# TensorE loads its down-weight columns into registers in groups instead of one per expert tile

## The chip, the cores and the metric

The kernel runs on one core of a Trainium2 chip. The metric is the device time of one execution in microseconds (us); the number that counts is the median of several executions. The trace comes from one further execution under the hardware profiler.

## The reference

Two blocks follow each other, each with a residual sum and a layer norm: a gated delta-rule attention over `x` of shape (16, 512, 128), with 16 heads of 8 channels, and a feed-forward layer with 8 experts of which each token uses the one with the largest router logit. What the change touches is the second block:

```python
routing_indices = jnp.argmax(router_logits, axis=-1)
for e in range(E):                                  # E = 8 experts
    xe = jnp.where(mask_e, hidden_states, 0.0)
    g = einsum('sbh,ih->sbi', xe, gate_w[e])        # 128 -> 352
    u = einsum('sbh,ih->sbi', xe, up_w[e])          # 128 -> 352
    ye = einsum('sbi,hi->sbh', silu(g) * u, down_w[e])   # 352 -> 128
    out = out + jnp.where(mask_e, ye, 0.0)
```

All is float32.

## The kernel before

**Two stages.** The first runs the attention. The 512 steps are cut into 16 windows of 32 steps, each window into 8 chain blocks of 4 steps. VectorE carries the recurrence from block to block; ScalarE copies the state out (`keep`), GpSimd multiplies it with the queries (`q_prod`), TensorE sums those products (`y_chunks`, `late_chunks`), and the layer norm, the transposition (`turn`) and the router (`router`) of each window follow one or two windows later. The second stage runs the experts: the 8192 tokens are sorted by expert into a DRAM array, so that each of 71 tiles of 128 rows belongs to one expert. The first part, 17 tiles (`TA`), is made from the tokens of six windows and starts while the last windows are still being finished; the second part, 54 tiles, needs the count of all tokens.

**Register values.** Which expert a tile has is known only on the chip. VectorE works out two small tables: `table_a` for the 17 tiles (14 steps, `s_table_a`; step 13 writes `expert_at[0]`) and `table_b` for the 54 (step 9 writes `expert_at[1]`). The DMA queue of SyncE (SP) reads the row and the expert of each tile, four values in one load (`row_and_expert`), and copies the gate and up weights of the expert into a tile buffer. TensorE reads the down weights in place: at each tile it loads one value from `expert_at`, multiplies it by 128 and uses it as the column of `down_we` (line 434, used in line 440).

**Order on TensorE.** Each engine has one instruction stream in program order; semaphores tie the streams together. In `expert_pe(step)` TensorE transposes the rows of tile `step+3` (line 419), multiplies gate and up weights for tile `step+2` (line 427, 12 matmul instructions), loads the register of tile `step` (line 434), and multiplies the down weights for that tile (line 440, 6 matmul instructions). In the last window of the first stage (`b.last` in `pe_body`, p is the window before the last) its stream is: ... `attention(p)`, `late_chunks("y1", 4, 6)`, `late_chunks("y1_6", 6, 7)` (line 756), `turn(p)` (line 713), `router(p)` (line 722). ScalarE has in its stream, in this order: `keep` of block 6, `x1_turned(p)` (line 964, waits for `turn(p)`), `keep` of block 7 (lines 897 and 901), `router_logits(p)`. After that the `b.tail` stream begins: TensorE `late_chunks("y1_7", 7, 8)` (needs GpSimd's `q_prod` of block 7, which needs the `keep` of block 7), `y_deltas` (line 661, needs VectorE's `y_prod`, line 1461, which needs the same `keep`), `y_sums` (line 745), and then expert steps -3 to 5 interleaved with the residual, attention, turn, router and count steps of the last window.

**Second part.** `finish_pe` runs steps 6 to 70. SP's `finish_sync` waits for `table_b`, fills the region ends, and loads weights and rows of the 54 tiles; TensorE waits for the rows of tile 17 at step 14.

Of the kernel before, what the change touches and what calls it, by code (L numbers as in the profile page):

```python
# [29 lines left out]
ALU = mybir.AluOpType  # L30
# [3 lines left out]
P = 128  # L34
# [8 lines left out]
E, I = 8, 352  # L43
# [3 lines left out]
NF = NT + E - 1  # L47
WA = 6
TA = -(-(WA * TW * P - E * (P - 1)) // P)
# [13 lines left out]
def block_kernel(nc, t):  # L63
    ctx = ExitStack()
    with ctx:
# [42 lines left out]
        coef, expert_f = sb("coef", [1, E]), sb("expert_f", [1, NF - TA])  # L108
# [71 lines left out]
        att.close()  # L180
        gate_up_we = sb("gate_up_we", [P, E, 2, I])
        down_we = sb("down_we", [P, IC, E, D])
        NR, NX, NV, NG, NH, NO = 32, 4, 24, 6, 3, 12
        PE_TAIL, ACT_TAIL, DVE_TAIL = 6, 4, 6
        w_tile = [sb(f"w_tile{n}", [P, I + IC * P]) for n in range(NG)]
        xs_t = [sb(f"xs_t{n}", [P, P]) for n in range(NX)]
# [53 lines left out]
        def table_a(eng, k):  # L240

            v = nc.vector
            at = 64
            counts, shifted, whole, ends = (side[0:1, at + n * E:at + (n + 1) * E] for n in range(4))
            past = side[0:1, at + 4 * E:at + 4 * E + TA * E].rearrange("p (s e) -> p s e", e=E)
            row, expert_ps = (side[0:1, at + 4 * E + TA * (E + n):at + 4 * E + TA * (E + n + 1)] for n in range(2))
            over_s = lambda x: x.unsqueeze(1).to_broadcast([1, TA, E])
            steps = iota_t[:, 0:TA].unsqueeze(2).to_broadcast([1, TA, E])
            if k:
                eng.wait_ge(s_table_a, k)  # L250
            else:
                eng.wait_ge(s_iota, 16)
            if k == 0:
                ins = v.tensor_copy(counts, end_of(WA)[0:1, :])
            if k == 1:
                ins = v.tensor_tensor(tiles_i[:, :], counts, region_at[0:1, :], ALU.subtract)
            if k == 2:
                ins = v.tensor_scalar(shifted.bitcast(I32), tiles_i[:, :], P.bit_length() - 1, None, ALU.logical_shift_right)
            if k == 3:
                ins = v.tensor_copy(whole, shifted.bitcast(I32))  # L260
            if k == 4:
                ins = v.tensor_tensor_scan(ends, ones[0:1, 0:E], whole, 0.0, ALU.mult, ALU.add)
            if k == 5:
                ins = v.tensor_tensor(past, over_s(ends), steps, ALU.is_le)
            if k == 6:
                ins = v.tensor_reduce(expert_f[:, 0:TA], past, AX, ALU.add)
            if k == 7:
                ins = v.tensor_reduce(expert_ps, past, AX, ALU.add)
            if k == 8:
                ins = v.tensor_scalar(coef[:, :], whole, -float(P), float(REGION), ALU.mult, ALU.add)  # L270
            if k == 9:
                ins = v.tensor_tensor(past, past, over_s(coef[:, :]), ALU.mult)
            if k == 10:
                ins = v.tensor_reduce(row, past, AX, ALU.add)
            if k == 11:
                ins = v.scalar_tensor_tensor(row, iota_t[:, 0:TA], float(P), row, ALU.mult, ALU.add)
            if k == 12:
                ins = v.scalar_tensor_tensor(row_expert[0][:, 0:TA], row, float(E), expert_f[:, 0:TA], ALU.mult, ALU.add)
            if k == 13:
                ins = v.tensor_copy(expert_at[0][:, 0:TA], expert_ps)  # L280
            if k == 14:
                ins = v.tensor_scalar(capped[:, 1:E + 1], ends, float(TA), None, ALU.min)
            if k == 15:
                ins = v.tensor_tensor(done_a[:, 0:E], capped[:, 1:E + 1], capped[:, 0:E], ALU.subtract)
            ins.then_inc(s_table_a, 1)

        def table_b(eng, first, last):

            v, SB = nc.vector, NF - TA
            past = side[0:1, 0:SB * E].rearrange("p (s e) -> p s e", e=E)  # L290
            row = side[0:1, SB * E:SB * E + SB]
            counts, shifted, whole = (side[0:1, SB * E + SB + n * E:SB * E + SB + (n + 1) * E] for n in range(3))
            over_s = lambda x: x.unsqueeze(1).to_broadcast([1, SB, E])
            for k in range(first, last):
                if k:
                    eng.wait_ge(s_table_b, k)
                if k == 0:
                    ins = v.tensor_copy(counts, end_of(NW)[0:1, :])
                if k == 1:
                    ins = v.tensor_copy(fill_at[:, :], counts)  # L300
                if k == 2:
                    ins = v.scalar_tensor_tensor(tiles_i[:, :], counts, float(P - 1), region_at[0:1, :], ALU.add, ALU.subtract)
                if k == 3:
                    ins = v.tensor_scalar(shifted.bitcast(I32), tiles_i[:, :], P.bit_length() - 1, None,
                                          ALU.logical_shift_right)
                if k == 4:
                    ins = v.tensor_copy(whole, shifted.bitcast(I32))
                if k == 5:
                    ins = v.tensor_tensor(whole, whole, done_a[:, 0:E], ALU.subtract)
                if k == 6:  # L310
                    ins = v.tensor_tensor_scan(counts, ones[0:1, 0:E], whole, 0.0, ALU.mult, ALU.add)
                if k == 7:
                    ins = v.tensor_tensor(past, over_s(counts), iota_t[:, 0:SB].unsqueeze(2).to_broadcast([1, SB, E]), ALU.is_le)
                if k == 8:
                    ins = v.tensor_reduce(expert_f[:, :], past[:, :, 0:E - 1], AX, ALU.add)
                if k == 9:
                    ins = v.tensor_copy(expert_at[1][:, :], expert_f[:, :])
                if k == 10:
                    ins = v.tensor_scalar(shifted, whole, -float(P), float(REGION), ALU.mult, ALU.add)
                if k == 11:  # L320
                    ins = v.scalar_tensor_tensor(shifted, done_a[:, 1:E + 1], float(P), shifted, ALU.mult, ALU.add)
                if k == 12:
                    ins = v.scalar_tensor_tensor(coef[:, :], done_a[:, 0:E], -float(P), shifted, ALU.mult, ALU.add)
                if k == 13:
                    ins = v.tensor_tensor(past, past, over_s(coef[:, :]), ALU.mult)
                if k == 14:
                    ins = v.tensor_reduce(row, past, AX, ALU.add)
                if k == 15:
                    ins = v.scalar_tensor_tensor(row, iota_t[:, 0:SB], float(P), row, ALU.mult, ALU.add)
                if k == 16:  # L330
                    ins = v.scalar_tensor_tensor(row, done_a[:, 0:1].to_broadcast([1, SB]), float(P), row, ALU.mult, ALU.add)
                if k == 17:
                    ins = v.scalar_tensor_tensor(row_expert[1][:, :], row, float(E), expert_f[:, :], ALU.mult, ALU.add)
                ins.then_inc(s_table_b, 1)
# [17 lines left out]
        def slot(tile):  # L352

            return (0, tile) if tile < TA else (1, tile - TA)
# [54 lines left out]
                eng.wait_ge(s_scat[n], 16 * len(range(n, NF, NO)))  # L409


        def expert_pe(eng, step):

            mm, tr = nc.tensor.matmul, nc.tensor.transpose
            tile = step + 3
            if tile < NF:
                eng.wait_ge(s_xs[tile % NR], 16 * (tile // NR + 1))
# [12 lines left out]
                    last.then_inc(done, 1)  # L430
            tile = step
            if 0 <= tile:
                part, n = slot(tile)
                at = eng.value_load(expert_at[part][0:1, n:n + 1], min_val=0, max_val=E - 1) * P
                if tile == 0:
                    eng.wait_ge(s_wmean, 3)
                after(eng, s_hid, tile)
                after(eng, s_sum, tile - 2)
                for c in range(IC):
                    last = mm(down_ps[tile % 2][:, 0:D], hid[tile % NH][:, c * P:(c + 1) * P],  # L440
                              down_we[:, c, :, :].rearrange("p e d -> p (e d)")[:, bass.ds(at, D)],
                              start=(c == 0), stop=(c == IC - 1))
                last.then_inc(s_down, 1)
# [184 lines left out]
        def pe_body(b):  # L628
# [80 lines left out]
            def turn(win):  # L709

                def go():
                    for i in range(TW):
                        last = tr(post_of(win)[:, i * P:(i + 1) * P], x1_all[:, win * TW + i, 0:D], ident[:, :])
                    return last
                b.wait(act, "x1_3", win)
                b.step("turn", win, go)
# [45 lines left out]
            if b.last:  # L762
# [17 lines left out]
                attention(p)  # L780
                late_chunks("y1", 4, 6)
                late_chunks("y1_6", 6, 7)
                turn(p)
                router(p)
                return
# [1035 lines left out]
```

## Time and profile before

| | us |
|---|---|
| median of 3 executions | 805.86 |
| lowest and highest | 801.91, 808.83 |
| the profiled execution | 804.28 |
| its span from the first to the last instruction | 802.5 |
| mean granted TensorE clock, as a share of full speed | 0.926 |

The 1.8 us between span and time lie around the profiled instructions. Lines of the profile name an engine (PE is TensorE, PEld its weight loads, DVE is VectorE, ACT ScalarE, POOL GpSimd, SP SyncE), a line of the kernel and the operands. An ending "q" (PEldq, SPq) marks instructions that the engine's sequencer executes itself, such as register loads; these are not counted as busy time. "x16" counts instructions merged into one row; times of merged rows run from the first start to the last end. In brackets stands the idle time of the engine before the row and what ended it; "issue" is time in which the profile shows nothing that the engine waited for.

### The profile page before, as it was taken

The page shows a single profiled execution, that of the slowest core. Times are in us where ns is not written, and L with a number is a line of the kernel's source. Part 1 is how long each engine was busy: PE and PEld are TensorE (multiplying, and loading weights), DVE is VectorE, ACT ScalarE, POOL GpSimd, SP SyncE. Part 2 cuts the span into 40 slices and gives each one's busy share as a digit, 9 for nine tenths or more (in the row PEclk, how much of TensorE's full clock was granted, in tenths as well). Part 3 has the DMA queues.
Part 4 walks back from the last instruction along what each step waited for, and adds up shares of the span by engine and source line. Part 5 has one row for each costly group of instructions (what it writes and reads, how often), then busy time and mean ns, then how long its engine had stood idle before and what let it go on. Part 6 is the DMA issues. An engine that isn't in the chain of part 4 may idle for free.

```text
span 802.5 us, 13616 instructions
## 1 busy us (share of the span) xinstructions
PE 678.3 (85%) x3513; PEld 503.4 (63%) x3513; DVE 605.9 (76%) x1535; ACT 419.8 (52%) x1286; POOL 660.5 (82%) x814
## 2 busy tenths in 40 slices
PE   3566879999999999889899898967868969999990
PEld 1223546675665756657566575755756969999990
DVE  3039999999999999999999999999984533343430
ACT  3553535756456564565645556523323346666661
POOL 0578989999999999999999999999866765766664
PEclk9798889999999999999999999968988999999995
DMA  4722333334333344333343223311735556767630
GB/s 103 190 72 64 97 90 83 96 83 116 110 84 93 86 109 124 83 93 86 102 124 91 82 74 95 102 34 50 273 112 171 210 191 201 251 230 240 230 111 11
DMA packets 135917, 97.27 MB, mean 121 GB/s; under 512 B 95630, under 2 KB 110225, under 8 KB 135714
## 3 DMA queue, kind: packets, MB, share of 16 engines
q1 hardware_dynamic: 130514, 87.66, 37.0%
q0 software_dynamic: 4320, 8.43, 3.2%
q8 instruction: 30, 0.49, 0.3%
q14 instruction: 45, 0.37, 0.2%
q10 hardware_dynamic: 1008, 0.31, 0.2%
HBM read 39.80 MB, written 31.43 MB: 89 GB/s over the span
## 4 chain that ended last, share of the span: by engine, by line
DVE 41%; PE 32%; POOL 14%; issue 6%; ACT 2%; DMA 2%; SPq 1%; POOLq 0%; DVEq 0%; ACTq 0%
PE banks L427 10%; PE banks L863 9%; DVE banks L1555 7%; DVE upd L1545 7%; DVE banks L1531 6%; DVE prod L1515 5%; PE banks L440 5%; DVE banks L1541 4%; DVE mix L1535 4%; POOL q_prod L1113 3%; DVE upd L1526 3%; POOL u L1113 2%; POOL kkqk L1113 2%; PE banks L635 1%; POOL solve L1113 1%
## 5 line engine op out<-in xcount | busy, mean ns | idle before, releaser
L1113 POOL TENSOR_TENSOR q_prod<-s_keep,q_gam 128x512 f32<-128x512 f32 x128 | 139.8, 1095 | 12.3 <-ACT s_keep L897 11.0
L897 ACT ACTIVATE s_keep<-banks 128x128 f32<-128x128 f32 x128 | 49.7, 389 | 165.6 <-DVE upd L1545 165.6
L648 PE MATMUL banks<-q_prod,ident 128*128 128x256 f32 x496 | 117.4, 391 | 22.2 <-POOL q_prod L1113 22.2
L648 PEld LDWEIGHTS banks<-q_prod,ident 128*128 128x128 f32 x496 | 94.3, 195 | 46.6 <-POOL q_prod L1113 33.9
L537 DVE TENSOR_TENSOR hid<-banks,silu 128x384 f32<-128x384 f32 x71 | 39.6, 558 | 96.1 <-PE banks L427 85.6
L427 PE MATMUL banks<-xs_t,w_tile 128*128 128x128 f32 x852 | 109.1, 279 | 3.5 <-ACT silu L468 3.5
L1555 DVE TENSOR_REDUCE banks<-upd 128x128 f32<-128x640 f32 x127 | 105.1, 828 | 7.2
L863 PE MATMUL banks<-kkqk,ident 128*128 128x320 f32 x256 | 92.7, 527 | 19.6 <-POOL kkqk L1113 13.7
L427 PEld LDWEIGHTS banks<-xs_t,w_tile 128*128 128x128 f32 x852 | 102.6, 195 | 4.5 <-issue 4.3
L1531 DVE TENSOR_REDUCE banks<-prod 128x64 f32<-128x576 f32 x128 | 93.7, 732 | 0.0
L635 PE MATMUL banks<-x_ct,w_proj 128*128 128x512 f32 x160 | 81.4, 642 | 14.3 <-DVE no_token L1753 11.4
L1515 DVE TENSOR_TENSOR prod<-banks,k_gam 128x512 f32<-128x512 f32 x128 | 88.3, 690 | 2.9
L863 PEld LDWEIGHTS banks<-kkqk,ident 128*128 128x128 f32 x256 | 58.7, 235 | 48.4 <-issue 20.7
L1545 DVE TENSOR_TENSOR upd<-banks,k_end 128x512 f32<-128x512 f32 x127 | 87.7, 690 | 1.9
L504 POOL DMA_INDIRECT out<-rows_out,xs x71 | 70.8, 998 | 19.8 <-issue 17.2
L339 POOL DMA_INDIRECT x_sorted<-x_all,place x64 | 62.6, 978 | 16.1 <-issue 15.4
L440 PE MATMUL banks<-down_we,hid 128*128 x426 | 59.5, 277 | 0.2 <-issue 0.2
L635 PEld LDWEIGHTS banks<-x_ct,w_proj 128*128 128x128 f32 x160 | 29.4, 199 | 44.3 <-issue 27.1
L1541 DVE TENSOR_REDUCE banks<-mix 128x64 f32<-128x256 f32 x128 | 54.6, 426 | 1.8
L1526 DVE TENSOR_TENSOR upd<-banks,decays 128x128 f32<-128x128 f32 x127 | 48.6, 383 | 8.1 <-POOL solve L1113 8.1
L1535 DVE TENSOR_TENSOR mix<-solve,banks 128x256 f32<-128x256 f32 x128 | 53.6, 418 | 1.0
L440 PEld LDWEIGHTS banks<-down_we,hid 128*128 128x128 f32 x426 | 53.4, 193 | 0.5 <-issue 0.4
(175 smaller groups left out, 1458.4 us busy)
## 6 DMA issues: line engine op xcount, KB each, us to landing
w_tile<-gate_up_we SPq DMA_DIRECT2D x71, 352.0 KB
xs<-x_sorted SPq DMA_DIRECT2D x71, 64.5 KB, 2.3
x_ct<-in_x_ct SPq DMA_DIRECT2D x16, 256.0 KB, 3.1
out<-beta SPq DMA_DIRECT2D x16, 256.0 KB, 2.6
out<-v_s SPq DMA_DIRECT2D x16, 256.0 KB, 2.6
b_h<-out SPq DMA_DIRECT2D x16, 256.0 KB, 3.3
v_h<-out SPq DMA_DIRECT2D x16, 256.0 KB, 3.4
q_dram<-kq_s SPq DMA_DIRECT2D x16, 256.0 KB, 3.9
```

The source lines that it names most:

```text
L427: last = mm(ps(tile)[:, c * P:(c + 1) * P], w_tile[tile % NG][:, g * I + c * P:g * I + (c + 1) * P], xs_t[tile % NX][:, :], start=True, st ...
L440: last = mm(down_ps[tile % 2][:, 0:D], hid[tile % NH][:, c * P:(c + 1) * P], down_we[:, c, :, :].rearrange("p e d -> p (e d)")[:, bass.ds( ...
L635: b.step(label, a, lambda: mm(out, w_proj[:, m, :], x, start=True, stop=True))
L648: i = mm(out, ident[:, :], q_prod[m][:, :, d, :], start=(m == 0 and d == 0), stop=(d == DH - 1), skip_group_check=True)
L863: i = mm(pre_ps[:, 2, 0:320], ident[:, :], kkqk[:, d, :], start=(d == 0), stop=(d == DH - 1))
L1113: b.step(label, win, lambda: tt(out, x, y, op))
L1515: v.tensor_tensor(pr[:, :, 0:DH].rearrange("p (e b j) d -> p e b j d", e=DH, b=2), s_in.unsqueeze(3).to_broadcast(wide), k_gam[par][:, c, ...
L1531: v.tensor_reduce(k_s, pr, AX, ALU.add).then_inc(s_read, 1)
L1535: v.tensor_tensor(mix[:, :, :, :], solve[par][:, c, :, :, :], k_s.rearrange("p (n j) -> p n j", j=C).unsqueeze(2).to_broadcast([P, DH * 2, ...
L1541: v.tensor_reduce(delta, mix[:, :, :, :], AX, ALU.add).then_inc(s_delta, 1)
L1545: v.tensor_tensor(upd[:, :, 0:C].rearrange("p (e b d) j -> p e b d j", e=DH, b=2), delta.rearrange("p (e b) j -> p e b j", b=2).unsqueeze( ...
L1555: v.tensor_reduce(after[:, 0:P], upd[:, :, :], AX, ALU.add).then_inc(s_state, 1)
```

## The change

Three edits. The two table steps that write `expert_at` multiply by 128 (`P`), so the registers hold columns instead of expert numbers. A new function `columns(first, last)` loads the values of several tiles with one load into as many registers; `column_of` keeps them by tile. It is called once for tiles 0 to 16, in the stream of the last window between `late_chunks("y1_6", 6, 7)` and `turn(p)`, behind a wait for `table_a`, and then every sixth step for six tiles of the second part, at the start of `expert_pe(step)` two tiles ahead (steps 15, 21, ..., 63). The load at each tile goes.

```diff
-        NR, NX, NV, NG, NH, NO = 32, 4, 24, 6, 3, 12
+        NR, NX, NV, NG, NH, NO, NE = 32, 4, 24, 6, 3, 12, 6
             if k == 13:
-                ins = v.tensor_copy(expert_at[0][:, 0:TA], expert_ps)
+                ins = v.tensor_scalar(expert_at[0][:, 0:TA], expert_ps, float(P), None, ALU.mult)
                 if k == 9:
-                    ins = v.tensor_copy(expert_at[1][:, :], expert_f[:, :])
+                    ins = v.tensor_scalar(expert_at[1][:, :], expert_f[:, :], float(P), None, ALU.mult)
+        column_of = {}
+
+        def columns(first, last):
+
+            part, at = slot(first)
+            _, loaded = nc.values_load_multi_w_load_instructions(
+                expert_at[part][0:1, at:at + last - first], engines=[mybir.EngineType.PE], min_val=0, max_val=(E - 1) * P)
+            column_of.update(zip(range(first, last), loaded))
+
         def expert_pe(eng, step):
             mm, tr = nc.tensor.matmul, nc.tensor.transpose
+            ahead = step + 2
+            if ahead >= TA and (ahead - TA) % NE == 0 and ahead < NF:
+                columns(ahead, min(ahead + NE, NF))
             tile = step
             if 0 <= tile:
-                part, n = slot(tile)
-                at = eng.value_load(expert_at[part][0:1, n:n + 1], min_val=0, max_val=E - 1) * P
+                at = column_of[tile]
                 late_chunks("y1_6", 6, 7)
+                if not b.dry:
+                    b.eng.wait_ge(s_table_a, n_table_a)
+                    columns(0, TA)
                 turn(p)
                 router(p)
```

## Rows read from the trace of the kernel before

**Rows 1.** Page, slices of the span, the lines of TensorE

```profile
PE   3566879999999999889899898967868969999990
PEclk9798889999999999999999999968988999999995
```

**Rows 2.** Chain of waits around the end of the chain blocks: start, us, what

```profile
593.63 1.09 POOL q_prod L1113
...
595.89 2.30 issue
...
598.22 1.10 POOL q_prod L1113
...
599.37 2.11 PE banks L756 x16
601.48 3.80 PE banks L661 x8
```

**Rows 3.** Timeline of the same stretch: start, us, engine, line, operands [idle before]

```profile
593.96 0.17 DVE L280 CAST expert_at<-banks 1x17 int32<-1x17 f32 x1
...
594.77 1.86 PEld L756 LDWEIGHTS banks<-q_prod,ident 128*128 128x128 f32 x16 [1.30 <-POOL q_prod L1113]
...
596.50 0.48 PEld L713 LDWEIGHTS banks<-ident,x_all 128*128 128x128 f32 x4
...
597.26 0.60 ACT L964 ACTIVATE x_ct<-banks 128x512 f32<-128x512 f32 x1 [3.60 <-PE banks L713]
597.75 0.38 ACT L897 ACTIVATE s_keep<-banks 128x128 f32<-128x128 f32 x1
...
598.28 0.69 DVE L1461 TENSOR_TENSOR y_prod<-banks,qkd 128x512 f32<-128x512 f32 x1 [3.68 <-ACT banks L901]
```

**Rows 4.** Line 434 from 666 to 778 us: minimum, median, maximum in ns

```profile
L434 PEldq TENSOR_LOAD <-expert_at x53: 299/367/1007, 665.8 to 776.1; - x53
L434 PEldq FUSED_REGOPS  x53: 151/151/151, 666.2 to 776.5; - x53
L434 PEldq SEQ_ASSERT  x53: 18/18/18, 666.4 to 776.7; - x53
```

**Rows 5.** Chain of waits, SP loads four registers with one load

```profile
657.36 0.90 SPq L366
658.29 0.15 SPq L366
658.55 0.15 SPq L366
658.81 0.15 SPq L366
659.06 0.15 SPq L366
659.48 0.48 SPq L375
660.07 0.09 SPq L382
```

**Rows 6.** Line 434 at single tiles: from 672.1 us, from 617 us

```profile
L434 PEldq TENSOR_LOAD <-expert_at x1: 810/810/810, 672.3 to 672.3; - x1
...
L434 PEldq TENSOR_LOAD <-expert_at x1: 492/492/492, 617.7 to 617.7; - x1
```

**Rows 7.** Timeline of weight loads in the second part, one tile

```profile
672.03 0.75 PEld L440 LDWEIGHTS banks<-down_we,hid 128*128 128x128 f32 x6
672.70 0.14 PEld L419 LDWEIGHTS banks<-ident,xs 128*128 128x128 f32 x1
672.81 1.42 PEld L427 LDWEIGHTS banks<-xs_t,w_tile 128*128 128x128 f32 x12
674.15 0.75 PEld L440 LDWEIGHTS banks<-down_we,hid 128*128 128x128 f32 x6
```

**Rows 8.** Timeline around the first expert tile

```profile
617.12 0.56 DVE L537 TENSOR_TENSOR hid<-banks,silu 128x384 f32<-128x384 f32 x1 [3.69 <-PE banks L427]
...
618.84 0.74 PEld L440 LDWEIGHTS banks<-down_we,hid 128*128 128x128 f32 x6 [0.36 <-issue]
```

**Rows 9.** Stretches: busy us (instructions) of each engine, granted clock, DMA share, GB/s

```profile
597.70:601.11 3.41, 2.80 (x24) 2.71 (x24) 2.80 (x7) 0.74 (x4) 2.42 (x3) 1.00 0.93 310
601.11:604.52 3.41, 3.41 (x8) 1.77 (x8) 3.34 (x3) 0.00 (x0) 2.55 (x3) 0.50 0.71 232
```

**Rows 10.** Timeline of weight loads where the second part begins

```profile
662.78 0.18 PEld L419 LDWEIGHTS banks<-ident,xs 128*128 128x128 f32 x1 [5.47 <-DMA xs<-x_sorted]
...
666.34 0.14 PEld L419 LDWEIGHTS banks<-ident,xs 128*128 128x128 f32 x1
```

## The prediction

> **What bounds the kernel now.** I read the page first. In its slices TensorE is at nine tenths or more from about 660 us to 780 us, with the clock full [rows 1]. Next I read the chain of waits, because three stretches must be told apart: the chain blocks up to about 594 us (VectorE sets the time), the change-over to about 662 us (a long chain through all engines), and the second part of the experts.
>
> In the second part one tile takes 674.15 − 672.03 = 2.12 us, and its 19 weight loads (6 + 1 + 12) follow each other every 2.12 / 19 = 0.112 us without a gap [rows 7]. So the 54 register loads of that part cost nothing today: TensorE's array never waits for one. The reason is the lead of the sequencer. The load that belongs to the down step at 674.15 starts at 672.3 [rows 6, 7], 1.85 us earlier, and it takes 0.81 us there with its check behind it, and still nothing is late. A lead of 1.85 us is 16 to 17 instruction pairs of 0.112 us.
>
> At the change-over the path is: GpSimd's `q_prod` of block 6, a wait of 2.30 us, `q_prod` of block 7, TensorE's `y1_7` (line 756), `y_deltas` (line 661), and on [rows 2]. The 2.30 us are the point of this change. In them TensorE runs `y1_6` from 594.77, `turn` from 596.50, ScalarE copies the turned tile at 597.26 (it had sat idle for 3.60 us until `turn` came) and only then, in its own order, runs `keep` of block 7 at 597.75; `q_prod` 7 and VectorE's `y_prod` (idle for 3.68 us) wait for that [rows 3]. So whatever holds `turn` back holds back all that ends the program.
>
> **What goes.** 71 single loads on TensorE. A load takes 0.37 us in the median (0.30 to 1.01), then a register operation of 0.15 us and an assertion of 0.02 us [rows 4]. At the first tile the down step starts with 0.36 us of "issue" before its weight load, right behind the register load that began at 617.7 [rows 6, 8]; 0.17 us of it is idle time of the array beyond the usual 0.19 us of a weight load. I count a gain of 0.2 us there, and nothing for the other loads of the first part (there the waits are for ScalarE and VectorE) and of the second (no gap). Bounds: 0 to 0.4 us.
>
> **What the two table steps cost.** A cast of 17 values takes 0.17 us [rows 3]; a multiplication of the same size is the same kind of pass. Nothing; a few hundredths at most.
>
> **The group of 17.** The wait for `table_a` itself is free: step 13 ends at 593.96 + 0.17 = 594.13, while TensorE is released into `y1_6` only at 594.77 [rows 3]. That margin of 0.6 us is the cover; were it gone, each us by which the table is late would come on top. What is not free is the load. SP shows what a group costs: one load, then for each of four values a register operation and an assertion, at 658.29, 658.55, 658.81 and 659.06, so 0.77 / 3 = 0.257 us for each value [rows 5]. TensorE's two instructions have the same lengths (0.15 and 0.02 us) [rows 4]. The trace has no group on TensorE; I take 0.26 us for a value there, as it is the same pair. The sequencer can go ahead of the array by 16 to 17 pairs, and `y1_6` is 16, so it is through with them at about 594.9. Then: 0.4 (load) + 0.05 + 17 x 0.26 (4.4) + 0.1 (turn's own wait) = 4.95 us, so `turn` starts at 599.85 instead of 596.50. Cost 3.35 us. From below: the sequencer reaches the load already when the table is done (594.2), 0.30 + 0.03 + 17 x 0.257 + 0.1 = 4.8, `turn` at 599.0, cost 2.5. From above: a load of 1.01 us and 0.30 us for a value, 594.9 + 6.2 = 601.1, cost 4.6. Behind TensorE's wait stand `turn`, `router` and the whole tail; for `turn` waits ScalarE, behind it `keep` 7, and for that GpSimd and VectorE. I see nothing on this path that absorbs it, so all of it reaches the end.
>
> **The clock.** 3.3 us more idle time on the array may cost clock. In the trace the stretch 597.70 to 601.11 ran at full clock (2.4 GHz) and the next, after TensorE had been busy only 2.80 of 3.41 us, at half (1.2 GHz) [rows 9]; most of `y_deltas` lies in that slow stretch. Moved by 3.3 us, `y1_7` falls into it and `y_deltas` may leave it. A half-clock stretch of 3.41 us costs at most 1.7 us of work. I take 0, bounds −1.9 (half of the 3.80 us of `y_deltas` [rows 2]) to +1.7.
>
> **The groups of six.** Nine of them. The first, at step 15, has cover: after the wait for the rows the array works at half clock from 662.78 to the next transposition at 666.34 [rows 10], 3.6 us, more than the group takes. The other eight come in the full stream. Each takes 0.45 (a load, above the median because long ones reach 1.01) + 0.05 + 6 x 0.26 (1.56) + 0.1 = 2.16 us against a lead of 1.85 us: 0.3 us of idle array, eight times 2.4 us. From below: 0.30 + 0.03 + 1.54 + 0.08 = 1.95, so 0.1 each, 0.8 us. From above an average group loses 0.6 us (load 0.75), 4.8 us. Since the array is the bound of this part, all of it counts.
>
> **Sum.** −0.2 + 3.35 + 0 + 2.4 = +5.55 us. On the profiled execution, 804.28 (span 802.5 and 1.8 around it), that is 809.8; that execution lies 1.6 us below the median of 805.86, so 811.4 as a median, +0.7%. About 1% (8 us) is what a measurement of this kernel can tell from no change, so this is "the same", on the slow side.
>
> **Rivals.**
> - *A: the sequencer does not stop at waits of queued instructions and can go far further ahead.* Then the load of 17 starts at 594.2 (cost 2.5 us), and a group of six vanishes in the lead: +2.3 us, 808.2. A lead of 2.2 us or more decides. Against it: the first tile's load begins at 617.7, just when the `hid` that the preceding up step waits for is done (617.12 + 0.56 = 617.68) [rows 6, 8], so the sequencer did stand at that wait; and in the second part the lead is 1.85 us at every tile.
> - *B: the lead before a group is short.* The groups stand at the head of a step, behind six down pairs. If a wait for `hid` or for the transposed rows binds there, the lead is perhaps ten pairs, 1.1 us, and each group loses 2.16 − 1.1 = 1.05 us: 8.4 instead of 2.4, in all +11.6, 817.4, slower. It decides from 0.6 us a group, where the sum passes 8 us. For it: in the first part such waits do bind (617.7). Against: in the second part every step runs at 2.12 us with the lead whole.
> - *C: the clock.* Two more half-clock stretches, 2 x 1.7 us: 814.8, slower. For it: one such stretch follows a shorter idle time already [rows 9]; against: later matmuls move with the path and may as well leave a slow stretch.
> - *D: the checks of each value are not made one by one,* so the change does what it says at little price: 594.9 + 0.6 lies inside `y1_6`, groups are hidden: −0.2, 805.7. SP's four pairs behind one load speak against it [rows 5].
>
> The Trainium skill bears on rival A: "Advanced Engine Details and Errata", Sequencer Loop and Engine Queue Depths, says that an engine instruction is pushed into a queue and waits there while the sequencer reads on, and gives TensorE a queue of 64. By that, with two instructions in a pair, the lead would be 32 pairs, 3.6 us as an estimate, and the sum that of A; the two rows named there show less.
>
> **How the numbers follow.** Forecast (both costs, the clock near 0) 0.60; A 0.07; B 0.15; C 0.13; D 0.05. Slower by over 1%: B and C, 0.28. Within 1%: forecast, A and D, 0.69 after 0.03 for faster by over 1%, which needs a gain of 8 us that no row offers and stands for what I overlook. The range goes from the lower bounds (−0.4 + 2.5 − 1.9 + 0.8 = +1.0, 806.9) to between C and B, 817.0. The forecast's own range is 808.5 to 814.
>
> **What would show it.** In the changed trace: one TensorE load with 17 pairs of register operation and assertion between the weight loads of line 756 and line 713, `turn` starting 3 to 3.5 us after the end of `y1_6`, ScalarE's line 964 idle for about 7 us instead of 3.6, and `q_prod` 7 as much later; in the second part a gap of about 0.3 us before line 419 at every sixth tile from the second group on, none elsewhere; the wait for rows of tile 17 later by the same 3.3 us. Wrong would be: `turn` hardly moved (D), no gaps (A), gaps of 1 us (B), more half-clock rows between 595 and 620 us (C).

## The result and the profile after

The changed kernel takes 821.39 us in the median, the kernel before 805.87 in the same runs: a ratio of 1.0184, 95% interval 1.0159 to 1.0208. It is slower by about 15 us; the forecast was 811.4, +0.7%, and the range ended at 817.0. The profiled execution took 822.66 us (span 820.9), 18.4 more than the profiled one before, so the two traces lie some 3 us further apart than the medians.

The slices of the page answer to [rows 1]: TensorE no longer stands at nine tenths through the second part.

```profile
PE   3566979999899998989989999697678879898990
PEclk9798899999999999999999999799769989999995
```

The register loads (line 417 now), in the stretch of the chain blocks and then in the second part, as minimum, median, maximum in ns, answer to [rows 4]:

```profile
L417 PEldq FUSED_REGOPS  x17: 146/146/165, 597.0 to 601.6; - x17
L417 PEldq SEQ_ASSERT  x17: 18/18/28, 597.2 to 601.8; - x17
L417 PEldq TENSOR_LOAD <-expert_at x1: 1563/1563/1563, 595.4 to 595.4; - x1
...
L417 PEldq TENSOR_LOAD <-expert_at x9: 842/972/2057, 669.6 to 783.7; - x9
```

One load for 17 values takes 1.56 us, and the nine loads for six values take 0.84 to 2.06 us, where I had put 0.4 and 0.45. The checks come one by one, 17 of them from 597.0 to 601.8, about 0.28 us each.

The timeline around the transposition answers to [rows 3] (line 767 was 756, 724 was 713, 978 was 964, 911 was 897):

```profile
595.32 1.86 PEld L767 LDWEIGHTS banks<-q_prod,ident 128*128 128x128 f32 x16 [1.31 <-POOL q_prod L1127]
...
601.89 0.71 PEld L724 LDWEIGHTS banks<-ident,x_all 128*128 128x128 f32 x4 [4.71 <-issue]
...
603.05 0.60 ACT L978 ACTIVATE x_ct<-banks 128x512 f32<-128x512 f32 x1 [8.84 <-PE banks L724]
603.54 0.38 ACT L911 ACTIVATE s_keep<-banks 128x128 f32<-128x128 f32 x1
...
604.07 1.68 DVE L1475 TENSOR_TENSOR y_prod<-banks,qkd 128x512 f32<-128x512 f32 x4 [9.06 <-ACT banks L915]
```

From the first weight load of the late chunks to the transposition it is now 6.57 us instead of 1.73, so 4.84 us are lost there; ScalarE, and behind it VectorE, wait 5.2 and 5.4 us longer than before.

In the second part, the timeline of the weight loads shows one long and one short gap (line 431 is the transposition, 451 the down step), with the two loads that belong to them:

```profile
685.05 0.75 PEld L451 LDWEIGHTS banks<-down_we,hid 128*128 128x128 f32 x6
687.71 0.14 PEld L431 LDWEIGHTS banks<-ident,xs 128*128 128x128 f32 x1 [1.90 <-issue]
...
689.85 0.14 PEld L431 LDWEIGHTS banks<-ident,xs 128*128 128x128 f32 x1
...
699.77 0.75 PEld L451 LDWEIGHTS banks<-down_we,hid 128*128 128x128 f32 x6
701.39 0.14 PEld L431 LDWEIGHTS banks<-ident,xs 128*128 128x128 f32 x1 [0.87 <-issue]
...
L417 PEldq TENSOR_LOAD <-expert_at x1: 2026/2026/2026, 683.8 to 683.8; - x1
...
L417 PEldq TENSOR_LOAD <-expert_at x1: 972/972/972, 698.6 to 698.6; - x1
```

The long group begins at 683.8, its load ends at 685.87, and 1.84 us later, after six checks, the transposition starts at 687.71. Without the group it would have started at 685.72, six weight loads after 685.05. So the group took 3.9 us against a lead of 1.9. The short one took 701.39 − 698.6 = 2.8. Long and short alternate. The waits of TensorE give the sums:

```profile
PE banks L431 <- issue: 9.5, 8, 1.9
...
PE banks L724 <- issue: 4.6, 1, 4.6
```

Eight gaps, as forecast, but of 9.5 us in idle time (11.5 us counted from start to start of the tiles beyond 2.12 us), not 2.4.

The 18.4 us between the two traces split like this: 0.6 before the late chunks, 4.8 at the transposition, 2.0 up to the transposition of the first expert tile because router and late chunks ran at half clock (granted 0.50 from 600 to 609 us), 1.3 given back up to the first tile of the second part (the wait for its rows shrank from 5.47 to 4.76 us), 0.4 at a slower start there, and 11.9 in the second part.

### The profile page after: what moved, and what is told of

Same layout as the page of the kernel before. It is cut to its first block, busy times and chain, and to the rows that moved or that the text cites. A ratio compares the mean times of both kernels' runs of the same rounds, so it can differ in the third digit from the quotient of the medians.

```text
span 820.9 us, 13555 instructions
## 1 busy us (share of the span) xinstructions
PE 683.1 (83%) x3513; PEld 506.8 (62%) x3513; DVE 605.9 (74%) x1535; ACT 419.7 (51%) x1286; POOL 661.2 (81%) x814
## 4 chain that ended last, share of the span: by engine, by line
DVE 38%; PE 33%; POOL 14%; issue 7%; ACT 3%; DMA 2%; SPq 1%; POOLq 0%; DVEq 0%; ACTq 0%
PE banks L439 10%; PE banks L877 8%; DVE banks L1569 7%; DVE upd L1559 6%; DVE banks L1545 5%; PE banks L451 5%; DVE prod L1529 5%; DVE banks L1555 4%; DVE mix L1549 4%; DVE upd L1540 3%; POOL q_prod L1127 3%; POOL kkqk L1127 2%; POOL u L1127 2%; PE banks L646 1%; POOL out L515 1%
```

## The experiments

The theory: what a group costs is the sequencer's own time (the load and one check for each value) less the lead that the sequencer has over the array at that place; and whatever is left over goes to the end of the program where the array, or a chain that hangs on it, is the bound. Rivals are named with each run.

**e1: the group of 17 alone.** The grouped loads of the second part go; a tile without a loaded column loads one as before.

```diff
-            if ahead >= TA and (ahead - TA) % NE == 0 and ahead < NF:
-                columns(ahead, min(ahead + NE, NF))
-                at = column_of[tile]
+                part, n = slot(tile)
+                at = column_of[tile] if tile in column_of else eng.value_load(
+                    expert_at[part][0:1, n:n + 1], min_val=0, max_val=(E - 1) * P)
```

> Only the group of 17 in the last window is kept; the 54 tiles of the second part load one register each, as before. Theory (the sequencer's own time, less its lead over the array, is the price, and the two parts of the change add up): the transposition of the last window's stream starts 4.8 us later than in the kernel before, the second part runs at 2.12 us a tile without gaps, about +5.5 us in all, 811.4. Rival (the second part alone makes the loss, since the delay of 4.8 us is caught up by waits later): within 1.5 us of before.

809.79 us, ratio 1.0052 (1.0026 to 1.0078): 4.2 us. In the timeline of weight loads the transposition is 6.68 us behind the late chunks, and the second part runs without gaps.

```profile
593.28 1.86 PEld L767 LDWEIGHTS banks<-q_prod,ident 128*128 128x128 f32 x16 [1.36 <-POOL q_prod L1127]
599.96 0.71 PEld L724 LDWEIGHTS banks<-ident,x_all 128*128 128x128 f32 x4 [4.82 <-issue]
```

The delay is not caught up: the transposition is 4.95 us later than in the trace of before, and 4.2 us (2.1 to 6.3) reach the end. It explains less than a third of the loss.

**e2: the groups of six alone.** The single loads of e1's second edit stay; the wait and the group ahead of the transposition go.

```diff
-                if not b.dry:
-                    b.eng.wait_ge(s_table_a, n_table_a)
-                    columns(0, TA)
```

> Only the groups of six are kept; the 17 tiles of the first part load one register each, as before. Theory: eight gaps ahead of the transposition, four of about 2.0 us and four of about 0.8 us, +11 us in all, 817, and the chain blocks as before. Rival (the gaps in the second part come from what the delay in the first part leaves behind, for example rows or weights that come late): no gaps and no change.

817.38 us, ratio 1.0161 (1.0125 to 1.0196): 13 us. TensorE's waits show the same eight gaps, though nothing is delayed in the first part; rows or weights that come late are not needed to make them.

```profile
PE banks L431 <- issue: 9.7, 8, 1.9
```

e1 and e2 together make 2.1%, against 1.84% (1.59 to 2.08) for both edits in one kernel; within the intervals the parts add up.

In e2's trace the gaps are 11.7 us from start to start, less than the 13 measured. The two tiles behind the gap at tile 48 took 3.34 and 2.67 us instead of 2.12, 1.8 us more, at a granted clock of 0.52 from 742 to 745 us; in the changed kernel's trace the tiles without a gap add only 0.3. Clock is thus a possible part of the difference; that the gap brought the clock down is not shown.

**e3: the wait without a load.** All tiles load one register each.

```diff
                     b.eng.wait_ge(s_table_a, n_table_a)
-                    columns(0, TA)
```

> TensorE waits for the first table between the late chunks and the transposition, but loads nothing there; all 71 tiles load one register each. Theory: the table is ready 0.6 us before TensorE gets there, so nothing changes, 806. Rival (the wait itself holds TensorE): the transposition is late by up to 4.8 us and the time is up to 811.

805.15 us, ratio 1.001 (0.9992 to 1.0028). The wait is free. The trace shows one thing more: the late chunks run at half clock here, and the transposition is 3.04 us behind them, with no idle time between.

```profile
592.64 3.26 PEld L767 LDWEIGHTS banks<-q_prod,ident 128*128 128x128 f32 x16 [2.15 <-POOL q_prod L1126]
595.68 0.87 PEld L724 LDWEIGHTS banks<-ident,x_all 128*128 128x128 f32 x4
```

Its stretches (busy us of each engine, then the granted clock, DMA share and GB/s) stand at half clock from 595 on although nothing was delayed:

```profile
595.00:598.00 3.00, 2.31 (x12) 1.91 (x11) 0.00 (x0) 0.99 (x3) 0.05 (x1) 0.50 0.53 181
598.00:601.00 3.00, 3.00 (x16) 3.00 (x16) 2.96 (x7) 0.20 (x1) 2.53 (x3) 0.50 0.96 324
```

This is no accident of e3. From the transposition to that of the first expert tile it takes 14.0 us here, 14.2 in e2 and 14.0 in e6 (below), where nothing was delayed either, and 13.4 in the changed kernel; the profiled execution of before, with 11.4, is the exception among the traces and had met a faster clock at this place [rows 9]. So the slow stretch after 598 in the changed kernel's trace is no price of the change. That accounts for some 2 of the 3 us by which the traces differ more than the medians. Beside e3 the transposition of e1 is late by 6.68 − 3.04 = 3.6 us, beside the trace of before by 4.95; the 4.2 us measured lie between.

**e4: the changed kernel without the checks.** One argument of the load leaves out the register operation and the assertion of each value.

```diff
-                expert_at[part][0:1, at:at + last - first], engines=[mybir.EngineType.PE], min_val=0, max_val=(E - 1) * P)
+                expert_at[part][0:1, at:at + last - first], engines=[mybir.EngineType.PE], min_val=0, max_val=(E - 1) * P,
+                skip_runtime_bounds_check_because="the table holds an expert below E times P")
```

> The changed kernel with the same ten group loads, but without the check of each value (a register operation and an assertion for each). Theory (the checks, 0.281 us for each value, are most of the price; the loads are 0.85 to 2.06 us): the transposition starts about 0.2 us late, the short loads vanish in the lead of 1.88 us, the four long ones leave gaps of about 0.3 us; +1.5 us on before, 807.4. Rival (the loads are the price, the checks run beside them): as the changed kernel, 820 to 822.

806.46 us, ratio 1.002 (1.0003 to 1.0036). The ten loads are about as long as in the changed kernel, and the transposition is 1.85 us behind the late chunks:

```profile
L417 PEldq TENSOR_LOAD <-expert_at x10: 836/1364/2039, 591.0 to 765.6; - x10
...
590.73 1.86 PEld L768 LDWEIGHTS banks<-q_prod,ident 128*128 128x128 f32 x16 [1.32 <-POOL q_prod L1128]
592.58 0.48 PEld L725 LDWEIGHTS banks<-ident,x_all 128*128 128x128 f32 x3
```

In the second part only the four long loads leave a gap, of 0.28 to 0.30 us each: 2.03 and some 0.13 us around the load, less 1.88. Without its 71 checks the change is nearly free; with them it costs 15 us. They were there before, too, but one at a time inside the lead.

**e5: the second table two words later** (e2 with a longer tile for the table, read from its third word).

```diff
-        expert_at = [sb(f"expert_at{n}", [1, NF - TA], I32) for n in range(2)]
+        expert_at_two = [sb(f"expert_at{n}", [1, NF - TA + 2], I32) for n in range(2)]
+        expert_at = [expert_at_two[0][:, 0:NF - TA], expert_at_two[1][:, 2:NF - TA + 2]]
```

> The kernel of e2 (groups of six, single loads in the first part), with the second table moved by two words, so that the groups begin at words 2, 8, 14, ... instead of 0, 6, 12, .... Theory (a load of six takes 0.85 us when its first word lies on a multiple of four words and 2.0 us otherwise): the long gaps of 2.0 us move to the transpositions of tiles 30, 42, 54 and 66, the short ones of 0.8 us to 24, 36, 48 and 60. Rival (every second load is long, whatever its place): long at 24, 36, 48 and 60 as in the changed kernel.

One execution, 822.2 us. The long and the short gaps have changed places; the first two in the timeline of TensorE (line 432 is the transposition) are those at tiles 24 and 30:

```profile
684.13 0.30 PE L432 MATMUL banks<-ident,xs 128*128 128x128 f32 x1 [0.72 <-issue]
...
698.91 0.30 PE L432 MATMUL banks<-ident,xs 128*128 128x128 f32 x1 [1.82 <-issue]
...
L418 PEldq TENSOR_LOAD <-expert_at x9: 907/1509/2208, 667.0 to 782.1; - x9
```

From start to start the gaps at tiles 24, 36, 48 and 60 are 0.86 to 0.96 us, those at 30, 42, 54 and 66 are 2.02 to 2.16. The four loads that begin on a multiple of four words take 0.91 to 0.97 us; of the five others four take 1.99 to 2.21, and the first 1.51. The length of a load hangs on the place of its first word, not on its turn.

**e6 and e8: groups of four, groups of eight** in the second part, e2 otherwise.

```diff
-        NR, NX, NV, NG, NH, NO, NE = 32, 4, 24, 6, 3, 12, 6
+        NR, NX, NV, NG, NH, NO, NE = 32, 4, 24, 6, 3, 12, 4
```

> Groups of four instead of six in the second part, single loads in the first. Theory (what counts is one group against a lead of 1.88 us): a load of four takes 0.3 us, with its checks 0.3 + 0.06 + 4 x 0.281 + 0.15 = 1.6 us, which is less than the lead, so no gaps and the time of before, 805. Rival (any group is dearer than its single loads; the price goes by the number of groups and values, not by the lead): thirteen groups with gaps of 0.5 us or more, 811 or more.

> Groups of eight in the second part, single loads in the first. Theory: all groups begin on a multiple of four words, so a load takes two blocks, 0.6 us; with checks 0.6 + 0.06 + 8 x 0.281 + 0.1 = 3.0 us, less the lead of 1.88 us: gaps of 1.1 us at the transpositions of tiles 26, 34, 42, 50, 58 and 66, 6.7 us in all. Rival (a load takes 0.14 us a value, as 0.85 us for six): 1.13 us for the load and gaps of 1.65 us.

Groups of four: 807.86 us, ratio 1.0017 (0.9994 to 1.0039), no change that can be measured. Groups of eight, one execution: 813.76 us, with gaps of 0.9 to 1.35 us, 7.2 us in all. The loads, of four and then of eight:

```profile
L417 PEldq TENSOR_LOAD <-expert_at x14: 329/344/741, 667.2 to 779.3; - x14
```

```profile
L417 PEldq TENSOR_LOAD <-expert_at x7: 593/688/924, 665.4 to 774.7; - x7
```

At the least four values take about as long as one, and eight twice that, which is less than six take. The price follows one group against the lead; more and smaller groups with as many checks cost nothing.

**e7: the group of 17 in another place**, behind `y_deltas`; groups of four in the second part.

```diff
                 y_deltas()
+                if not b.dry:
+                    b.eng.wait_ge(s_table_a, n_table_a)
+                    columns(0, TA)
                 y_sums(p, post_ps[:, 0:2 * T])
```

> The group of 17 with its checks stands between y_deltas and y_sums instead of ahead of the transposition; groups of four in the second part. Theory (the place is the price: there TensorE has eight long matmuls in its queue and then waits for ScalarE's square): the 6.4 us of the load run beside y_deltas, y_sums is at most 1 us late, in all 0 to +1 us, 805 to 806. Rival (6.4 us of the sequencer's time cost the same wherever they stand): +4.2 us as in e1, 809.

807.2 us, ratio 1.0014 (0.9992 to 1.0036). The load of 17 takes 1.73 us from 602.3, and what TensorE waits for ahead of the sums (line 758) is ScalarE's square, not the sequencer:

```profile
608.49 0.60 ACT L934 ACTIVATE y_sq<-banks 128x512 f32<-128x512 f32 x1 [7.18 <-PE banks L674]
609.14 1.86 PEld L758 LDWEIGHTS banks<-y_sq,ident 128*128 128x128 f32 x16 [0.88 <-ACT y_sq L934]
```

The same 17 checks that cost 4.2 us ahead of the transposition cost nothing measurable here. The cover is only just long enough: the last check ends at 609.01 us, the square at 609.09.

**e9: eight values ahead of the transposition** (`columns(0, 8)`), single loads elsewhere.

> The group ahead of the transposition is cut from 17 to 8 values (tiles 0 to 7); all other tiles load one register each. Theory (load of two blocks 0.6 us, eight checks of 0.281 us): the transposition starts 0.1 + 0.6 + 0.06 + 8 x 0.281 + 0.1 = 3.1 us after the first weight load of the late chunks, against 6.6 us with 17 values, so it is 0.1 to 1.4 us late according to how fast the late chunks run, 805.5 to 807. Rival (a fixed price of a group in this place): as e1, 6.6 us and 809.

807.84 us, ratio 1.0009 (0.9984 to 1.0034). The transposition is 3.31 us behind the late chunks (3.1 forecast), only 0.34 us of it idle, since they ran mostly at half clock (granted 0.50 from 594 to 597 us):

```profile
593.13 2.97 PEld L767 LDWEIGHTS banks<-q_prod,ident 128*128 128x128 f32 x16 [2.00 <-POOL q_prod L1127]
596.44 0.71 PEld L724 LDWEIGHTS banks<-ident,x_all 128*128 128x128 f32 x4 [0.34 <-issue]
```

**e10: everything that costs nothing, together:** e7 with the edit of e4.

> All that was found to cost nothing put together: groups of four in the second part, the group of 17 between y_deltas and y_sums, and no checks of the values. Theory: every load lies inside TensorE's lead, and what is left to win is the 0.2 us at the first expert tile and some hundredths at others: 0 to -0.4 us, no change that can be measured. Rival (71 loads and checks held TensorE back in the first part in a way that the profile does not show): 1 us or more faster.

807.03 us, ratio 1.0004 (0.998 to 1.0027). Nothing that can be measured was left to win; no version beats the kernel before.

## Why the prediction was wrong

*The path and the wait.* The reading of the 2.30 us at the end of the chain blocks held: what delays `turn` delays ScalarE's `keep` 7 and all that follows (e1), and the wait for the table costs nothing (e3).

*The group of 17.* Forecast 3.35 us with bounds 2.5 to 4.6; measured 4.2 (e1), 4.84 between the traces. The mechanism was right and two terms were too small: the load took 1.56 us instead of 0.4, a check 0.28 instead of 0.26. Part of the delay is hidden where the late chunks run at half clock (3.6 us beside e3), which the forecast did not weigh; that the time came out near it is in part luck.

*The groups of six.* This is the step that failed, and it is a term of the sum that was mis-sized. I put the load of a group at 0.45 us, a little above the median of a load of one value [rows 4], as if the number of values did not matter; the load of four in [rows 5] had taken 0.90 us on SP, and I did not use it. It is 0.84 to 0.97 us where the group begins on a multiple of four words and 2.0 to 2.06 where it does not. What a group costs is a small difference between two larger numbers, 2.16 − 1.85 in the forecast, so 0.5 and 1.6 us more of load turned 0.3 us into 0.8 and 2.0, and the eight gaps into 11.5 us instead of 2.4; e2 measures 13. My bound from above let an average load be 0.75 us: I had no row with a group of six, and took the longest single load as the far end, where a load of six as six loads was to be bounded (6 x 0.37 = 2.2 us for the load alone). A group would then take 3.9 us and the eight gaps 16.6; in place of 2.4 in the sum that is about 826 us, above the 821.4 measured. The forecast's own range, 808.5 to 814, is not what its bounds add up to, either: with the clock at 0 they give 808.8 to 815.3.

*The lead and the first group.* Right: in the second part the lead is 1.88 us in all traces wherever the array runs at full clock without a gap, 16 pairs whether a load stands ahead of a down step or of a transposition, and with it the sums of e4 (2.16 − 1.88 = 0.28), e6 (no gap) and e8 (3.0 − 1.88 = 1.1) come out. The first group, at step 15, was hidden or nearly so: 3.91 us between the two transpositions there, against 3.56 before [rows 10] and 3.87 in e1, which has no group there.

*The gain, the table steps and the clock.* The gap of 0.36 us before the first down step is gone from the changed trace; e10 shows that nothing of it can be measured at the end. The multiplication of 17 values takes 0.17 us, as the cast did. The clock taken at 0 holds at the change-over (e3), though the reading of [rows 9] rested on a trace that was faster there than all others; in the second part it is open (e2).

*The rivals.* B came near in size (1.05 us a group and 817.4, against 1.4 on average and 821.4) but for a wrong reason: the lead was whole, the group was too long. C's price at the change-over, 3.4 us on top of the delay, does not fit: e1 is 4.2 us slower in all, which the delay alone (3.6 to 4.95) accounts for, and the half-clock rows stand there in e2, e3 and e6 without any delay. D holds only if the checks are taken out (e4). A fails at both places: in the changed kernel the first table was written by 594.6, but the load of 17 began only at 595.39, just behind the first of the late chunks that had waited for GpSimd until 595.32; and groups of 3.0 and 3.9 us left gaps of about 1.1 and 2.0 us. Where no queued instruction waits, the usable lead ahead of a register load is 16 pairs.

For A, "Advanced Engine Details and Errata" of the Trainium skill, Engine Queue Depths, gives TensorE a queue of 64: with two instructions in a pair that would be an estimated 3.6 us of lead, and groups of eight (3.0 us) would have left no gap, those of 3.9 us one of 0.3. The traces show the longer gaps; the measurement decides.

## What to carry to other kernels

A register load that hides behind the array's queued work is free; its price is not its length but what sticks out beyond the lead, so grouping many short hidden loads into one long one can only cost, unless the group still fits the lead. Read the lead from the trace (start of the load to start of the work that needs it), add up load and checks of the whole group, and put a group that does not fit where the engine waits for others anyway. When a cost is the difference of two larger numbers, bound each by the worst row that can be built, not by the longest one seen.

## What was not expected of the hardware

A load of several values from the on-chip memory into registers can take several times as long as a load of one. On TensorE one value takes 0.30 us at the least and four 0.33; eight take 0.59; six take 0.84 when the first word lies on a multiple of four of its table and about 2.0 when it lies two words further (e5 moves the long ones by moving the table; one of them took 1.51); 17 take 1.55 to 2.19. The shortest times roughly fit blocks of four aligned words and single words for the rest, each about 0.3 us (six: one block and two words; misplaced six: six words; 17: four blocks and one word). That this is how the sequencer does it is not shown; it was not tried further, for example with a start one word off.
